# The relu of the time steps made by VectorE from TensorE's bank in all chunks

## The diff under test

In all four chunks the relu is made by VectorE, with an add of the bias and a max with zero, from the bank of z. Its place in VectorE's order is that of ScalarE's Abs. The bank is free when VectorE's relu has read it. GpSimd's second sum waits for the relu in all chunks.

```diff
+VECTOR_RELU = (0, 1, 2, 3)
...
 # S1: relu0 and relu1 get places in chunks 1, 2 and 3: -20, -12, -9, as sp0, sp1, exp, c1
...
+        def relus(c, p):
+            return sum(cq in VECTOR_RELU for cq, _, _ in S1_PARTS[:p + 1])
...
 # GpSimd, stage1, before the second sum
-                    if c == 0:
+                    if c in VECTOR_RELU:
                         for h in range(H):
-                            pool.wait_ge(s_relu[h], p + 1)
+                            pool.wait_ge(s_relu[h], relus(c, p))
...
 # ScalarE, stage1
-                        if c == 0:
+                        if c in VECTOR_RELU:
                             nc.scalar.activation(scc[:, h, t0:t1], zp, ACT.Abs, bias=zb).then_inc(s_abs[h], 1)
                         else:
                             nc.scalar.activation(scc[:, h, t0:t1], zp, ACT.Abs, bias=zb)
                             nc.scalar.activation(sca[:, h, t0:t1], zp, ACT.Relu, bias=zb).then_inc(s_abs[h], 1)
...
 # VectorE, stage1
-                    if f"relu{h}" in now:
+                    if f"relu{h}" in now and c in VECTOR_RELU:
                         dve.wait_ge(s_abs[h], p + 1)
+                        if c:
+                            dve.wait_ge(s_soft, 2 * p - 2)
                         dve.wait_ge(s_xc, p + 1)
                         nc.vector.tensor_scalar(sca[:, h, t0:t1], plan["1", p, f"dt{h}"][:, 0:n],
                                                 vec[:, R_DTB + h:R_DTB + h + 1], 0.0, ALU.add,
                                                 ALU.max).then_inc(s_relu[h], 1)
...
 # TensorE, stage1
-                        bank = claim(plan["1", p, f"dt{h}"], (s_abs[h] if c else s_relu[h], p + 1))
+                        bank = claim(plan["1", p, f"dt{h}"], (s_relu[h], relus(c, p)) if c in VECTOR_RELU else
+                                     (s_abs[h], p + 1))
```

More of the change, by code:

```diff
@@ L89 @@
          xh0=-28, rh0=-27, xc=-27, proj=-25, xh1=-25, rh1=-24, sres=-24, pj=-23, dt0=-22, dt1=-22, bTp=-21,
-         c1=-20, exp=-20, soft=-20, sp0=-20, sp1=-20, bT=-17, delta=-11, ln=-10, uTp0=-9, uTp1=-2, uT0=1,
-         uT1=1),
+         c1=-20, exp=-20, relu0=-20, relu1=-20, soft=-20, sp0=-20, sp1=-20, bT=-17, delta=-11, ln=-10, uTp0=-9,
+         uTp1=-2, uT0=1, uT1=1),
     dict(xln=-86, xb=-60, xlnp=-53, res0=-32, xlnT=-32, xc0=-31, rh0=-29, xc1=-27, xh0=-23, res1=-22, xh1=-22,
          xc=-21, rstd=-20, proj=-18, rh1=-18, pj=-16, sres=-16, dt0=-14, dt1=-14, bTp=-13, soft=-13, c1=-12,
-         exp=-12, sp0=-12, sp1=-12, bT=-11, ln=-11, delta=-9, uTp0=-5, uT0=-1, uTp1=-1, uT1=0, stats=6),
+         exp=-12, relu0=-12, relu1=-12, sp0=-12, sp1=-12, bT=-11, ln=-11, delta=-9, uTp0=-5, uT0=-1, uTp1=-1,
+         uT1=0, stats=6),
     dict(xln=-49, xlnp=-47, xlnT=-44, res0=-42, rh0=-38, xc0=-33, xc1=-28, xc=-27, xh0=-27, res1=-25, xh1=-25,
          proj=-22, rh1=-21, pj=-19, bTp=-18, bT=-15, sres=-15, stats=-15, dt1=-14, dt0=-12, soft=-10, c1=-9,
-         exp=-9, ln=-9, sp0=-9, sp1=-9, delta=-5, uTp0=-3, uTp1=-3, uT0=-1, uT1=1, xb=3, rstd=8),
+         exp=-9, ln=-9, relu0=-9, relu1=-9, sp0=-9, sp1=-9, delta=-5, uTp0=-3, uTp1=-3, uT0=-1, uT1=1, xb=3,
+         rstd=8),
 )
```

## What the kernel has to compute

```python
xc = silu(conv(x_in))                                   # [b, l, 256]
d_raw, Bm, Cm = split(xc @ x_proj_w + x_proj_b, 3)      # 16 each
delta = softplus(d_raw @ dt_proj_w + dt_proj_b)         # [b, l, 256]
dA  = exp(delta[..., None] * A)                         # 16 states per channel
dBx = (delta * xc)[..., None] * Bm[:, :, None, :]
h   = dA_t * h + dBx_t                                  # a scan over l
y   = sum_n(h * C_t) + xc * D_skip
out = (y * silu(res)) @ out_proj_w + out_proj_b
# then: x + ffn(layernorm(x)), x + gated scan(layernorm(x)), x + ffn(layernorm(x))
```

## Where the time went without the edit

| what | before |
|---|---|
| time, median of 2 runs | 330.43 us (327.27 and 333.6) |
| the profiled execution, its own time | 329.72 us |
| its span | 328.0 us |
| TensorE busy | 271.1 us (83%) |
| VectorE (DVE) busy | 274.0 us (84%) |
| ScalarE (ACT) busy | 269.8 us (82%) |
| GpSimd (POOL) busy | 252.8 us (77%) |
| mean granted clock of TensorE | 0.932 |

### Profiler output for the unedited kernel

One profiled execution on the slowest core, in us unless ns is written; L12 is line 12 of the kernel. 1 busy time (PEld: TensorE's weight loads), 2 busy tenths in 40 slices (PEclk: granted clock), 3 DMA queues, 4 the chain that ended last, 5 costly groups with the idle time before them and its releaser, 6 DMA issues. The chain is left out here.

```text
span 328.0 us, 5239 instructions
## 1 busy us (share of the span) xinstructions
PE 271.1 (83%) x1630; PEld 206.8 (63%) x1630; DVE 274.0 (84%) x433; ACT 269.8 (82%) x545; POOL 252.8 (77%) x231
## 2 busy tenths in 40 slices
PE   5979797594999788689899998578876896997984
PEld 5745354394967666566567795545565885766873
DVE  2757839579996999489999999867899999998796
ACT  1277899999999998999999989998999896643250
POOL 2422198899999798899869989999998997942532
PEclk9795879979799999589999998988997999999999
DMA  7405100304303301302002303103023023000002
GB/s 224 124 5 212 83 0 0 131 0 155 112 32 128 112 19 51 120 0 125 5 15 115 128 5 137 31 0 130 16 113 127 4 60 134 0 2 0 3 2 64
DMA packets 9487, 22.32 MB, mean 68 GB/s; under 512 B 1322, under 2 KB 6420, under 8 KB 7412
## 3 DMA queue, kind: packets, MB, share of 16 engines
q1 hardware_dynamic: 9172, 21.20, 18.6%
q10 hardware_dynamic: 288, 0.79, 0.7%
HBM read 20.68 MB, written 1.31 MB: 67 GB/s over the span
## 5 line engine op out<-in xcount | busy, mean ns | idle before, releaser
L586 POOL TENSOR_TENSOR hC<-hst,crep 128x512 f32<-128x512 f32 x124 | 176.1, 1450 | 19.7 <-DVE hst L1071 13.2
L786 ACT ACTIVATE bxT<-uT,bT 128x256 f32<-128x256 f32 x224 | 95.0, 498 | 0.0
L1101 PE MATMUL bx<-ident,bxT 128*128 128x128 f32 x480 | 70.3, 290 | 24.3 <-ACT bxT L786 17.3
L796 ACT ACTIVATE dA<-delta,aneg 128x512 f32<-128x512 f32 x128 | 84.6, 712 | 0.0
L1101 PEld LDWEIGHTS bx<-ident,bxT 128*128 128x128 f32 x480 | 57.5, 148 | 41.2 <-ACT bxT L786 26.2
L1071 DVE TENSOR_TENSOR_SCAN hst<-dA,hst,bx 128x512 f32<-128x512 f32 x60 | 73.0, 1262 | 11.3 <-ACT dA L796 8.2
L1071 DVE TENSOR_TENSOR_SCAN hst<-dA,bx 128x512 f32<-128x512 f32 x60 | 69.1, 1200 | 12.8 <-PE bx L1101 9.5
L1279 PE MATMUL yT<-ident,hC 128*128 128x128 f32 x512 | 70.0, 283 | 1.2 <-ACT ysb L737 1.1
L1279 PEld LDWEIGHTS yT<-ident,hC 128*128 128x128 f32 x512 | 61.6, 147 | 6.5 <-issue 4.0
L1205 PE MATMUL side<-xT,wkg 128*128 128x512 f32 (+1 forms) x64 | 29.7, 577 | 3.7 <-ACT xT L719 1.9
L1146 PE MATMUL side<-xlnT,wtap 128*128 128x512 f32 (+1 forms) x64 | 26.1, 548 | 0.0
(11 more groups left out here) (182 smaller groups left out, 418.1 us busy)
## 6 DMA issues: line engine op xcount, KB each, us to landing
crep<-bc_scr SPq DMA_DIRECT2D x16, 1024.0 KB, 4.8
xt<-in_L_attn_a_x_dram SPq DMA_DIRECT2D x4, 256.0 KB, 3.8
brep<-bc_scr SPq DMA_DIRECT2D x4, 256.0 KB, 3.1
out_dram<-xt SPq DMA_DIRECT2D x3, 256.0 KB, 2.3
crep<-in_L_attn_a_conv_w_dram ACTq DMA_DIRECT2D x1, 512.0 KB
wkg<-in_L_attn_b_W_ugg_dram SPq DMA_DIRECT2D x1, 384.0 KB, 4.3
win<-_L_attn_a_in_proj_w_dram ACTq DMA_DIRECT2D x1, 256.0 KB, 3.2
out_dram<-xt SPq DMA_DIRECT2D x2, 128.0 KB, 1.8
```

The lines of the kernel that those rows point to most:

```text
L586: nc.gpsimd.tensor_tensor(hC[:, s % N_HC, h], states(s)[:, h], crep[:, q % N_CREP, s % PER_CREP, :], ALU.mult).then_inc(hc_done, 1)
L786: last = nc.scalar.activation(bxT[:, t % N_BXT, j, :], uT[:, par, j, :], ACT.Copy, scale=bT[:, par, j, n:n + 1])
L796: nc.scalar.activation(dA[:, s % N_DA, h, :], delta[:, par, h, :], ACT.Exp, scale=aneg[:, h, n:n + 1]).then_inc(dA_done, 1)
L1101: last = nc.tensor.transpose(bank[:, j * 128:(j + 1) * 128], src[:, j, :], ident[:, :])
```

## On the chip

Slower: a run takes 1.8% more time than it did.

The changed kernel takes 335.15 us (median of 11 runs, 333.84 to 336.86) against 330.52 us before (median of 10 runs, 327.27 to 334.03). The ratio is 1.0183, 95% interval [1.0138, 1.0227]: slower by 1.8%. The medians lie 4.6 us apart, or 1.4%. The time lies above the predicted range of 325.5 to 333.5 us. The profiled execution took 334.5 us with a span of 332.8 us, 4.8 us more than before.

What follows compares the result with a forecast made beforehand. ScalarE was taken to bound the kernel around the first affected relu (19.97 of 20 us), VectorE from 260 us on. Of the chunk gains about 1 us reaches the end: 330.4 less 1 gives 329.4 us, between 325.5 and 333.5.

Steps and rivals of the forecast that it cites:

- A wide relu costs VectorE an estimated 0.75 us: Six wide relus given to VectorE: each between 0.48 and 0.96 us, estimated 0.75 us, 4.5 us in all.
- In chunk 1 the relus fit into VectorE's wait: Ahead of chunk 1's correction: two relus, 1.5 us, fit into VectorE's 2.33 us wait for ScalarE's Exp; some 1.4 us off.
- In chunk 2 up to 1.4 us, in chunk 3 nothing: Chunk 2's correction starts up to 1.5 us later, gain 0 to 1.4 us; chunk 3's relus use up 1.36 us gained.
- GpSimd has under 1 us of room: GpSimd, busy 19.10 of 20 us between 60 and 80 us, returns part of the gain; about 1 us reaches the end.
- The way to the other side: Chunk 3: correction 1.5 us late, held bank delays TensorE as much; last chunk slips up to 3 us, giving 333.4 us.

## Afterwards

### Why the prediction was wrong

The prediction was 329.4 us, about 1 us less than before, and the kernel took 335.15 us, 1.8% more than before (interval 1.4 to 2.3%).

The main cause is one scan of VectorE. It is the first of chunk 1 (the second of the four chunks of 512 tokens) and reads both `dA` and a product made by GpSimd (`bxd`) from SBUF. It took 1.31 us before the change and 8.32 us after, since six products of GpSimd went ahead of it without a gap. Between that step and three steps later the kernel lost 7.1 us: some 4.8 us up to the next step, and 2.4 us behind it, in which TensorE's matmuls, after 4.7 us of idle time, ran at a granted clock of 0.57 and took 6.1 us instead of 4.1. With GpSimd made to wait until that step's scans were done, and all relus left on VectorE, the kernel took 328.97 us. With the relus of chunk 1 alone moved it took 334.03 us (332.25 for the kernel before, run beside it), with those of chunks 2 and 3 alone 327.21 us (330.12 beside it).

Point by point:

- **A wide relu costs VectorE an estimated 0.75 us, 4.5 us in all.** Right: 0.73 us, 4.4 us in all.
- **In chunk 1 the relus fit into VectorE's wait, and about 1.4 us come off.** Right in its place: three steps behind the relu the kernel had gained 1.4 us. Nine steps later, still ahead of the long scan, the gain was gone, most of it in two waits of VectorE for TensorE (0.57 and 0.33 us).
- **In chunk 2 up to 1.4 us, in chunk 3 nothing.** Around chunk 2's relus the trace shows no gain. Around chunk 3's it won 1.3 us, but the trace with only chunk 1's relus moved won 1.5 us there too, so this gain is not shown to come from the relus.
- **GpSimd has under 1 us of room and returns part of the gain; about 1 us reaches the end.** This is the step that failed: nothing of the gain reached the end, and 7.1 us were lost where GpSimd and VectorE met. GpSimd was taken as a limit on speed, by its busy share. It was also held up, and its order in time against VectorE changed. The prediction did not follow the bank to its next claim in chunk 1. VectorE's relu stands behind two scans and frees the bank of z (`dt0`) at 61.34 us, where ScalarE freed it at 60.38. The next to claim that bank is TensorE's turning of the normalised input (`xln`) for chunk 2, which then waited 2.35 us instead of 0.49. The transposes for GpSimd came behind it, GpSimd waited 3.30 us instead of 0.19, and it ended `bxd` 1.2 us later, or 2.1 us later counted from the steps ahead of the relu, while VectorE by that count came at the same time. With that turning placed 11 half-steps later (a step is two half-steps), and the relus left on VectorE, the kernel took 328.66 us and the scans of that step 4.54 us instead of 9.50 (3.45 before the change). That fits this chain but does not prove it, since GpSimd's `bxd` came late there too, and so did VectorE.
- **The way to the other side: the correction of chunk 3 comes late and the banks hold up TensorE, 333.4 us.** The bank did hold up TensorE, but at chunk 1's relus. The wait for GpSimd's sum in chunk 3 rose only from 2.46 to 2.71 us.

The Trainium skill, "SBUF — State Buffer", section "Who interferes with whom", states that a VectorE instruction with two SBUF inputs contends with a GpSimd instruction that reads SBUF, because its second input comes through a read interface that the two share. It also states that the shared ports are an exclusive lock and that the order of issue decides who is blocked. The trace agrees that the scan waited while GpSimd multiplied (8.32 us beside it, 1.28 us with GpSimd silent), and the first product began 0.19 us ahead of the scan; here the scan let six instructions pass, not one.

What stays open is why the scan got in ahead of the next product in the kernel before and only behind six here. Making VectorE wait 0.76 us for `bxd` in the kernel before did not bring the long lockout (2.17 us); waits of 0.16, 0.85 and 1.29 us with chunk 1's relus moved did (8.32 or 8.33 us each time). In one of these the first product began 0.19 us ahead of the scan, as it did where the scan took 2.17 us, so that distance does not decide it either. That all runs of the changed kernel had the lockout was not seen run by run; every one of its 11 runs is at 333.84 us or above.

### What to carry to other kernels

When the reader of a bank moves to another engine, find the next claim of that bank in TensorE's order and everything that stands behind it; the price may fall due there, not at the reader. Where VectorE reads two operands from SBUF beside a long row of GpSimd products, a shift of two microseconds between the two can cost the whole row, so look in the trace for VectorE instructions that take several times their usual duration and end just after GpSimd falls silent. A gain that fits into a wait is worth its size only if the engines still meet in the same order afterwards.

### What the runs showed of the hardware

- A scan of 128x512 with both inputs in SBUF took 1.28 us alone, 2.17 us when one GpSimd product of 1.28 us was under way, and 8.32 us when six went ahead. In each of these held cases it ended 1.08 to 1.09 us after the last product ahead of it, and the six products ran at a pace of 1.23 us from start to start. The holding goes both ways: in the kernel before the change the two products beside the two scans of that step took 2.19 and 2.20 us instead of 1.28.
- The same holding was seen with other VectorE instructions that read two SBUF operands: `xc` took 4.86 and 4.83 us in two kernels instead of 1.42, `delta` 4.74 instead of 2.22, each time ending 1.08 or 1.09 us after a product of GpSimd.
- TensorE's granted clock was 0.75 in a stretch of 5 us with 0.86 us of work, 0.57 in the next 5 us, and back at 1.00 in the 5 us behind them.
